# Two layers over a sequence: transposes of x on VectorE, products of the input gate on GpSimd

### What does this kernel compute?

```python
def setup_inputs(seed=0):
    # x (64, 64, 256) f32: batch, steps, features; cond_1024 (64, 256) f32
    # W_f, W_i, W_h (256, 256), b_f, b_i, b_h (256,), Wx, Wh (256, 256), b (256,), all f32
    ...

def reference(x, cond_1024, L0_cond_W_f, ..., L1_cond_b):
    def _L0_cond_ref(input_seq, initial_hidden, W_f, b_f, W_i, b_i, W_h, b_h):
        EPS = 1e-08
        forget_gate = jax.nn.sigmoid(jnp.einsum('bsd,hd->bsh', input_seq, W_f) + b_f)
        input_gate = jax.nn.sigmoid(jnp.einsum('bsd,hd->bsh', input_seq, W_i) + b_i)
        gate_sum = forget_gate + input_gate + EPS
        forget_norm = forget_gate / gate_sum
        input_norm = input_gate / gate_sum
        candidate = jnp.einsum('bsd,hd->bsh', input_seq, W_h) + b_h
        new_info = input_norm * candidate
        log_ret = jnp.log(forget_norm + EPS)
        log_cumprod = jnp.cumsum(log_ret, axis=1)
        B, _, H = log_cumprod.shape
        padded = jnp.concatenate([jnp.zeros((B, 1, H), dtype=log_cumprod.dtype), log_cumprod], axis=1)
        scaling = jnp.exp(log_cumprod[:, -1:, :] - padded[:, :-1, :])
        hidden = jnp.cumsum(scaling * new_info, axis=1)
        hidden = hidden + jnp.exp(log_cumprod) * initial_hidden[:, None, :]
        return hidden

    def _L1_cond_ref(x, h0, Wx, Wh, b):
        xp = jnp.einsum('ntd,dh->nth', x, Wx) + b
        def step(prev_h, xp_t):
            next_h = jnp.tanh(xp_t + prev_h @ Wh)
            return (next_h, next_h)
        _, h = jax.lax.scan(step, h0, jnp.swapaxes(xp, 0, 1))
        return jnp.swapaxes(h, 0, 1)
    x = x + _L0_cond_ref(x, cond_1024, L0_cond_W_f, ..., L0_cond_b_h)
    x = x + _L1_cond_ref(x, cond_1024, L1_cond_Wx, L1_cond_Wh, L1_cond_b)
    return x
```

### What does the change do?

Chunks n = 2 to 7 are transposed by VectorE in 32x32 blocks inside SBUF. The blocks reach their places by the load, which for these chunks has eight issues in pieces of 128 bytes; the result of the transpose goes to the part of `r_d` that the sigmoids of the same chunk write later, and the splits read it there. The transposes of n = 0 and 1 stay on TensorE. The input gate's products with the inverse for n = 0 to 6 are made by GpSimd, that for n = 7 by VectorE. The order of the calls on all engines is new, as are the tables that place splits and pieces of the projection between the steps; sums over the tables are the same. Left out below are renamed semaphores and waits of the same kind as those shown, the tables of pieces, and VectorE's order behind the first stage but for one hunk.

```diff
@@ -118,19 +120,23 @@
         o_stored = [sem(f"o_stored{q}") for q in range(2)]
 
 
+        def block_rows(tensor, c, q, h):
+
+            rows = tensor[h * 32:(h + 1) * 32, c * T:(c + 1) * T, :]
+            return rows.rearrange("b t (a q r) -> q b (t a) r", a=HALVES, q=4)[q]
+
         def chunk_rows(tensor, c):
             return tensor[:, c * T:(c + 1) * T, :].rearrange("b (j k) d -> j b (k d)", j=2)
 
         def pair_rows(c, j):
             return out[:, c * T:(c + 1) * T, :].rearrange("b (k j) d -> j b k d", j=2)[j]
...
         def cols(t, n=1):
             return slice(t * B, (t + n) * B)
+
+        def x_cols(n):
+
+            return ps[:, XT:XT + 2] if n < WHOLE else r_d[:, chunk_of(n) + 1]
 
         def half_cols(th):
             return cols(th * T // 2, T // 2)
...
@@ -166,11 +172,11 @@
 
         SPLIT_AFTER = [{},
                        {3: ((2, 0),), 4: ((2, 1),)},
-                       {1: ((3, 0), (3, 1))},
-                       {0: ((4, 0),), 1: ((4, 1),), 7: ((5, 0), (5, 1))},
-                       {6: ((6, 0),), 7: ((6, 1),)},
-                       {7: ((7, 0),)},
-                       {0: ((7, 1),)},
+                       {1: ((3, 0),), 2: ((3, 1),)},
+                       {0: ((4, 0),), 1: ((4, 1),), 7: ((5, 0),)},
+                       {0: ((5, 1),), 7: ((6, 0), (6, 1))},
+                       {7: ((7, 0), (7, 1))},
+                       {},
                        {}]
 
         FIRST_HALF = {0: 1, 3: 3}
...
@@ -209,12 +215,28 @@
 
         def x1_count(c, th):
             return 2 * c + th + 1 if c < 2 else 3 + c
+
+        POOLED = 7
+
+        def i_scaled(engine, n):
+
+            if n < POOLED:
+                engine.wait_ge(i_inv_ready, n + 1)
+            else:
+                engine.wait_ge(i_inv_late_ready, n - POOLED + 1)
 
         block = ctx.enter_context(nc.Block())
 
         @block.sync
         def _(sp):
             def load_x(n):
+                if n >= WHOLE:
+                    for h in range(2):
+                        for q in range(4):
+                            rows = x_rows[q * 32:(q + 1) * 32, n % 2, h * T * B:(h + 1) * T * B]
+                            sp.dma_start(rows.rearrange("b (n r) -> b n r", r=32), block_rows(x, chunk_of(n), q, h))\
+                                .then_inc(x_landed[n % 2], 16)
+                    return
                 for j in range(2):
                     sp.dma_start(x_rows[j * B:(j + 1) * B, n % 2, :], chunk_rows(x, chunk_of(n))[j])\
                         .then_inc(x_landed[n % 2], 16)
...
@@ -228,14 +250,14 @@
             sp.dma_start(wx_f[:, :, :], wx.rearrange("(a p) d -> p a d", p=P)).then_inc(wx_landed, 16)
             sp.dma_start(wh_f[:, :, :], wh.rearrange("(a p) d -> p a d", p=P)).then_inc(wh_landed, 16)
             for n in range(2, NCH):
-                sp.wait_ge(xt_in_psum, n - 1)
+                sp.wait_ge(xt_ready, n - 1)
                 load_x(n)
             for c in range(NCH - 2):
                 sp.wait_ge(o_rows_ready, c + 1)
                 for h in range(2):
                     for q in range(4):
                         rows = o_rows[q * 32:(q + 1) * 32, c % 2, h * T * B:(h + 1) * T * B]
-                        sp.dma_start(out_block(c, q, h), rows.rearrange("b (n r) -> b n r", r=32))\
+                        sp.dma_start(block_rows(out, c, q, h), rows.rearrange("b (n r) -> b n r", r=32))\
                             .then_inc(o_stored[c % 2], 16)
             sp.wait_ge(o_late_rows_ready, 2)
             for j in range(2):
@@ -267,6 +289,12 @@
                 nc.gpsimd.dma_start(x_lo[:, c].bitcast(F32), x_hi[:, c].bitcast(F32), accum_op=ALU.add)\
                     .then_inc(x_whole[c], 16)
 
+            def i_by_den(n):
+
+                pool.wait_ge(inv_ready, n + 1)
+                nc.gpsimd.tensor_tensor(q_s[:, chunk_of(n)], q_s[:, chunk_of(n)], den[:, n % RING], ALU.mult)\
+                    .then_inc(i_inv_ready, 1)
+
             def out_sum(c, th):
 
...
@@ -275,11 +303,35 @@
                 nc.gpsimd.dma_start(den[:, c % RING, :, half_cols(th)], h_t[:, c % 2, :, half_cols(th)],
                                     accum_op=ALU.add).then_inc(o_sum[c % 2][th], 16)
 
-            for c in CAND_ORDER:
-                whole_x(c)
-            for c in range(NCH - 1):
-                for th in range(2):
-                    out_sum(c, th)
+            i_by_den(0)
+            i_by_den(1)
+            i_by_den(2)
+            i_by_den(3)
+            i_by_den(4)
+            whole_x(0)
+            i_by_den(5)
+            i_by_den(6)
+            whole_x(7)
+            whole_x(6)
+            whole_x(1)
+            whole_x(2)
+            out_sum(0, 1)
+            out_sum(0, 0)
+            whole_x(3)
+            whole_x(5)
+            out_sum(1, 0)
+            whole_x(4)
+            out_sum(1, 1)
+            out_sum(2, 0)
+            out_sum(2, 1)
+            out_sum(3, 0)
+            out_sum(3, 1)
+            out_sum(4, 0)
+            out_sum(4, 1)
+            out_sum(5, 0)
+            out_sum(5, 1)
+            out_sum(6, 0)
+            out_sum(6, 1)
 
         @block.scalar
...
@@ -291,8 +343,8 @@
                     act.dma_start(bias[:, g, :], b.rearrange("(a p) -> p a", p=P)).then_inc(bias_landed, 16)
 
             def split_x(n):
-                act.wait_ge(xt_in_psum, n + 1)
-                nc.scalar.activation(x_hi[:, chunk_of(n)], ps[:, XT:XT + 2], ACT.Copy).then_inc(x_hi_ready, 1)
+                act.wait_ge(xt_ready, n + 1)
+                nc.scalar.activation(x_hi[:, chunk_of(n)], x_cols(n), ACT.Copy).then_inc(x_hi_ready, 1)
 
             def split_w(g):
...
@@ -378,30 +430,30 @@
             split_x(0)
             split_w(0)
             split_w(1)
+            sigmoids(0)
             split_x(1)
-            sigmoids(0)
+            inverses((0,))
+            nc.scalar.preload_act_table_set("sigmoid_and_others")
             split_x(2)
-            inverses((0,))
             sigmoids(1)
+            first_state()
+            split_w(2)
+            layer1_weight()
             split_x(3)
             sigmoids(2)
+            inverses((1, 2,))
             split_x(4)
-            inverses((1, 2,))
             sigmoids(3)
-            split_w(2)
-            layer1_weight()
-            first_state()
+            move_candidate(7)
             split_x(5)
             sigmoids(4)
+            inverses((3, 4,))
             split_x(6)
-            inverses((3, 4,))
             sigmoids(5)
+            move_candidate(6)
             split_x(7)
-            move_candidate(7)
             sigmoids(6)
             inverses((5, 6,))
-            move_candidate(6)
-            nc.scalar.preload_act_table_set("sigmoid_and_others")
             sigmoids(7)
             inverses((7,))
             move_candidate(1)
...
@@ -436,11 +488,17 @@
                 nc.vector.tensor_tensor(wt_lo[:, g], ps[:, WT[g]].rearrange("p (a h) -> p a h", a=HALVES),
                                         wt_hi[:, g].bitcast(F32), ALU.subtract).then_inc(wt_lo_ready, 1)
 
+            def transpose_x(n):
+
+                dve.wait_ge(x_landed[n % 2], 32 + 128 * ((n - WHOLE) // 2 + 1))
+                rows = x_rows[:, n % 2, :].rearrange("p (h t a r) -> p t h (a r)", h=2, t=T, a=HALVES)
+                nc.vector.transpose(x_cols(n).rearrange("p a (m s) -> p m a s", s=32), rows).then_inc(xt_ready, 1)
+
             def denominator(n):
                 c = chunk_of(n)
                 dve.wait_ge(gate_ready, 4 * n + 4)
                 if n >= RING:
-                    dve.wait_ge(i_inv_ready, n - RING + 1)
+                    i_scaled(dve, n - RING)
                     dve.wait_ge(u_ready, n - RING + 1)
                 nc.vector.scalar_tensor_tensor(den[:, n % RING], r_d[:, c + 1], EPS, q_s[:, c], ALU.add, ALU.add)\
                     .then_inc(den_ready, 1)
...
@@ -450,14 +508,14 @@
                 dve.wait_ge(inv_ready, n + 1)
                 nc.vector.tensor_tensor(r_d[:, c + 1], r_d[:, c + 1], den[:, n % RING], ALU.mult).then_inc(u_ready, 1)
 
-            def i_by_den(n):
+            def i_by_den_late(n):
                 dve.wait_ge(inv_ready, n + 1)
                 nc.vector.tensor_tensor(q_s[:, chunk_of(n)], q_s[:, chunk_of(n)], den[:, n % RING], ALU.mult)\
-                    .then_inc(i_inv_ready, 1)
+                    .then_inc(i_inv_late_ready, 1)
 
             def by_suffix(n):
                 c = chunk_of(n)
-                dve.wait_ge(i_inv_ready, n + 1)
+                i_scaled(dve, n)
                 dve.wait_ge(suf_steps, T * (n + 1))
                 if c in multiplied and c in PRODUCTS:
                     dve.wait_ge(w_ready, 2 * PRODUCTS.index(c) + 2)
...
@@ -645,105 +703,104 @@
             weight_split(0)
             chunk_split(0)
             weight_split(1)
+            denominator(0)
             chunk_split(1)
-            denominator(0)
+            transpose_x(2)
```

(182 more changed lines are left out.)

2 lines of the change are left out of this document (removed), and 12 rows, old and new, of the table PIECES.

### Where does the old version spend its time?

One profiled execution on the slowest core, in us unless ns is written; L12 is line 12 of the kernel. 1 busy time (PEld: TensorE's weight loads), 2 busy tenths in 40 slices (PEclk: granted clock), 3 DMA queues, 4 the chain that ended last, 5 costly groups with the idle time before them and its releaser, 6 DMA issues.

```text
span 180.7 us, 3032 instructions
## 1 busy us (share of the span) xinstructions
PE 169.9 (94%) x1107; PEld 151.7 (84%) x1107; DVE 139.3 (77%) x297; ACT 112.8 (62%) x231; POOL 24.4 (14%) x28
## 2 busy tenths in 40 slices
PE   6889999899999999999999999899999999999990
PEld 6768878668888888886898889799999999999980
DVE  0053559799999989999999999999999999840131
ACT  3218996999999899855533363635655564744450
POOL 1000000000100011233020220222202222221100
PEclk9999999999999999999999999999999999999997
DMA  4995430440060060899804214328496978849426
GB/s 113 237 270 150 120 102 14 116 118 0 4 118 0 0 116 0 160 189 190 160 4 60 39 19 62 58 42 132 75 132 106 138 110 122 137 74 152 73 50 188
DMA packets 34991, 17.84 MB, mean 99 GB/s; under 512 B 27232, under 2 KB 32800, under 8 KB 34976
## 3 DMA queue, kind: packets, MB, share of 16 engines
q0 software_dynamic: 4960, 7.87, 26.7%
q1 hardware_dynamic: 28928, 9.77, 25.0%
q10 hardware_dynamic: 1088, 0.00, 0.4%
HBM read 5.57 MB, written 4.19 MB: 54 GB/s over the span
## 4 chain that ended last, share of the span: by engine, by line
PE 68%; ACT 14%; DVE 10%; issue 3%; DMA 2%; SPq 0%
PE ps L1100 33%; PE ps L1071 10%; PE ps L958 6%; PE ps L964 6%; PE ps L960 6%; PE ps L1079 4%; PE ps L949 4%; ACT den L318 3%; DMA x_rows<-in_x 2%; DVE suf L484 2%; ACT den L321 2%; ACT L315 2%; ACT x_hi L295 2%; ACT L310 1%; DVE r_d L451 1%
## 5 line engine op out<-in xcount | busy, mean ns | idle before, releaser
L1100 PE MATMUL ps<-h_t,wh_f 128*128 128x128 f32 x504 | 69.5, 279 | 1.5 <-ACT h_t L346 1.4
L1100 PEld LDWEIGHTS ps<-h_t,wh_f 128*128 128x128 f32 x504 | 62.4, 191 | 4.8 <-ACT h_t L346 3.6
L346 ACT ACTIVATE h_t<-ps,bias 128x64 f32<-128x64 f32 x112 | 32.7, 315 | 40.2 <-PE ps L1100 36.6
L958 PE MATMUL ps<-x_hi,wt_lo 128*128 128x512 f32 x96 | 38.2, 398 | 1.3 <-ACT r_d L310 0.7
L960 PE MATMUL ps<-x_hi,wt_hi 128*128 128x512 f32 x96 | 37.4, 390 | 0.0
L964 PE MATMUL ps<-x_lo,wt_hi 128*128 128x512 f32 x96 | 29.7, 391 | 0.0
L275 POOL DMA_DIRECT2D den<-h_t x14 | 16.7, 1195 | 64.8 <-ACT h_t L346 64.8
L958 PEld LDWEIGHTS ps<-x_hi,wt_lo 128*128 128x128 f32 x96 | 18.0, 188 | 5.6 <-issue 2.1
L964 PEld LDWEIGHTS ps<-x_lo,wt_hi 128*128 128x128 f32 x96 | 17.9, 188 | 4.1 <-DVE x_lo L431 0.3
L960 PEld LDWEIGHTS ps<-x_hi,wt_hi 128*128 128x128 f32 x96 | 18.0, 188 | 3.5
L552 DVE SCALAR_TENSOR_TENSOR r_d<-r_d 128x128 f32<-128x128 f32 x64 | 18.1, 283 | 0.2
(11 more groups left out here) (71 smaller groups left out, 221.0 us busy)
## 6 DMA issues: line engine op xcount, KB each, us to landing
x_rows<-in_x SPq DMA_DIRECT2D x16, 256.0 KB, 4.0
x_lo<-x_hi POOLq DMA_DIRECT2D x8, 512.0 KB, 5.0
den<-h_t POOLq DMA_DIRECT2D x14, 256.0 KB, 4.0
out_x<-x_rows SPq DMA_DIRECT2D x50, 64.0 KB, 2.2
out_x<-x_rows SPq DMA_DIRECT2D x2, 256.0 KB, 3.7
out_x<-x_rows SPq DMA_DIRECT2D x2, 192.0 KB, 2.7
h_t<-in_L_cond_W_f SPq DMA_DIRECT2D x1, 256.0 KB, 4.5
h_t<-in_L_cond_W_i SPq DMA_DIRECT2D x1, 256.0 KB, 6.2
```

The source lines that it names most:

```text
L346: nc.scalar.activation(h, z, ACT.Tanh, bias=bias[:, 3, a:a + 1]).then_inc(h_ready, 1)
L958: last = nc.tensor.matmul(to, w_lo[:, dk, rows], x_hi[:, c, dk], start=dk == 0, stop=False, skip_group_check=True)
L1100: return nc.tensor.matmul(bank[:, :, cols(t // 2)], wh_f[:, dk, a * P:(a + 1) * P], twice, start=False, stop=dk == 1, skip_group_check=True)
```

### What were the times without the change?

| what | value |
|---|---|
| median of three runs | 182.83 us |
| time of the profiled execution | 182.59 us |
| its span in the profile | 180.7 us |
| TensorE matmuls busy | 169.9 us (94%) |
| VectorE busy | 139.3 us (77%) |
| ScalarE busy | 112.8 us (62%) |
| GpSimd busy | 24.4 us (14%) |
| granted TensorE clock, mean | 0.993 |
| loads of x: 16 issues of 256 KB | 4.0 us from issue to landing (median) |
| stores of blocks in 128-byte pieces: 64 KB an issue | 2.2 us from issue to landing (median) |

### What happened to the run time?

The kernel now needs 9.1% more time.

The changed kernel takes 199.56 us (median of four runs, 198.03 to 199.88) against 182.79 us of the kernel before: slower by 16.8 us, a ratio of 1.091 with a 95% interval of 1.0858 to 1.0962. Its profiled execution took 199.69 us, with a span of 197.7 us and a mean granted clock of 0.948 (0.993 before).

What follows compares the result with a forecast made beforehand. VectorE closes the first stage. It loses seven scalings (8.5 us) and gains six transposes (7.4): 1.1 us net, plus 2.5 from order makes 3.6, of which 2.5 is booked: 182.8 - 2.5 = 180.3 us, range 177.3 to 184.0.

Steps and rivals of the forecast that it cites:

- the first stage closes on VectorE: Gates, ratios, candidates and suffix products, up to about 86 us, end with VectorE's sum; earlier hand-over reaches the end nearly whole.
- VectorE's six transposes: In the first stage VectorE gains six transposes of x, priced by its transposes of the output: 6 x 1.24 = 7.4 us.
- 2.5 us of gain: At the end of the kernel: 2.5 us booked of 1.1 + 2.5 = 3.6 us, as ScalarE has little idle time.
- two of the transposes: Those of chunks 2 and 3 go into VectorE's 4.5 us idle from 20 to 30 us, taking 2.5 us from the crowded part.
- The loads in 128-byte pieces: Loads of x for the transposes on VectorE: eight issues a chunk, 2.2 us to landing, nothing charged.
- time in hand: First stage: the seven products on GpSimd can wait, as most are read only by later multiplications.
- the named way to the other side: First stage: VectorE slowed beside GpSimd's seven products, 1.22 us each, 8.5 us in all, giving 188.8 us; half gives 184.6.

### Why was the prediction wrong?

**Main cause.** While a GpSimd product of 128x1024 float32 elements ran, a VectorE instruction with two inputs in SBUF that came behind it was held until GpSimd was done. A suffix step (128x128 elements) of 0.29 us took 2.37 us. Six suffix steps and one sum of the gates were held so, and this cost VectorE 14.9 us in the first stage, whose end VectorE sets. With nothing but the seven products moved to GpSimd the kernel took 193.7 us against 182.4; with all of the change but these products left out, 179.8; with the whole change, 199.6.

**What bounds the place: right.** The prediction said that the first stage closes on VectorE and that its delay goes nearly whole into the end. The stage ended 15.5 us later, the kernel 16.8.

**The work moved: right in size.** It took VectorE's six transposes for 7.4 us; they took 7.4. It booked 2.5 us of gain if GpSimd's work cost VectorE nothing; the kernel in which GpSimd has no such work gained 2.6, and its VectorE was busy for 8.2 us of the ten from 20 to 30, where it had been 5.5, as the prediction had placed two of the transposes. The loads in 128-byte pieces were charged nothing: they took 2.5 us from issue to landing, and this same kernel, which has them, is faster than the one before.

**The step that failed: the products on GpSimd as free.** The prediction gave them "time in hand", since their results are read late. That is so, no instruction waited for one of them; but it asks only when the result is needed, not what the instruction keeps from others while it runs. The hindrance was the named way to the other side, with 188.8 us as its worst, counted as one scaling (1.22 us) for each product. What each cost was nearly the length of GpSimd's own instruction: 14.9 / 7 = 2.1 us of stalls, for a product that takes 2.43 us at its shortest. The price should have been that of the slower engine's instruction, not of VectorE's. At 14.9 us for 8.5 the same sum gives 182.8 - 2.5 + 14.9 = 195.2 us, outside the range that was given.

**What followed and was not in the sum.** Between 195.2 and the 199.6 measured lie some 4 us. Beside the kernel without the products, VectorE stood idle for 2.7 us more in the first stage, and what is left behind the stage took 1.6 us more. The chain of waits shows a way to such a loss: the split of x came late behind the held suffix steps, TensorE stood idle for 3.3 us, and its next matmuls took 0.43 us each instead of 0.23, at a granted clock of 0.70 from 40 to 50 us and 0.72 from 60 to 70. TensorE's busy time is 173.9 us where the same matmuls took 165.0 in the kernel without the products. How much of the 4 us is the clock alone was not measured apart.

**The transposes with the new order were no gain of their own.** With the products back on VectorE and the transposes kept, the kernel took 187.2 us, 4.7 more than before. The transposes took about 5 us of work off TensorE (busy for 169.9 us before, and for 165.0 with the transposes moved and the products left out), which does not set the end of the stage, and brought 7.4 to VectorE, which does. This kernel's order was not tuned for it, so that a part of the 4.7 may be order.

What the Trainium skill says on this agrees for the whole products. Its page "SBUF — State Buffer", section "SBUF: two separate sides", describes the pair of ports that VectorE and GpSimd share as an exclusive lock which the one that starts first has for its whole instruction, also where the VectorE instruction has two SBUF inputs and the GpSimd one reads SBUF. The trace agrees: 2.37 us for a step of 0.29 behind a product, and in the other direction a product of 3.43 us where `ratio` had started 0.06 us earlier, against 2.43 at the shortest. With each product cut into eight instructions the measurement gives less than the whole instruction: a step behind a piece of at least 0.46 us took only 0.43 to 0.45 us, 0.15 more than alone, so that VectorE was held for less than the piece's recorded time. The Trainium skill's page "GPSIMD Engine Reference", section "3.1 Elementwise — side-by-side cycle accounting", gives about 2.6 cycles an element for a tensor_tensor; at the page's 1.2 GHz an estimate from it is 1024 x 2.6 / 1.2 = 2.2 us, and the trace has 2.43.

### What carries over to other kernels?

Before elementwise work goes from VectorE to GpSimd, ask what VectorE does meanwhile. If those are instructions with two inputs in SBUF, count GpSimd's full time for the work (2.1 us of loss for each product here) and not VectorE's (1.22 us) as added to VectorE, so that the move loses even though GpSimd stood idle. Cutting each product into eight instructions lowered the loss to 1.2 us, about what VectorE takes for the product itself: that kernel took 188.0 us in its one run, against 187.2 with the products on VectorE. So it limits the harm and gains nothing.

The busy share hides such a loss, as the held time counts as busy: VectorE's was 77% before and 77% after. Look for instructions of one line and shape whose mean or longest time grew; a group of short, dependent steps shows it at once (289 to 514 ns here).

### What did the runs show of the hardware?

- Who starts first goes first: `ratio`, 0.05 us ahead of the product, kept its 1.24 us, and such a product took up to 3.43 us, 1.0 more than the shortest; a `ratio` that came 1.1 us behind the start of a product took 3.41 us. GpSimd's start is the trace's, and a wait at its beginning counts as part of the instruction.
- Only VectorE's instructions with two inputs were seen held: a transpose of 128x1024, with one input, kept its 1.23 us beside the pieces of a product cut in eight, while a ratio there took 1.48 instead of 1.22. Beside a whole product no transpose ran in these kernels.
- The holding is for each GpSimd instruction, and it doesn't fill the instruction's recorded time when that is short: with pieces of 128 columns at 0.64 us each, suffix steps of 0.29 us took 0.43 to 0.45 us and none over 0.55. With this the kernel took 188.0 us in one run, instead of 199.6, while GpSimd was busy with the products for 36.0 us instead of 20.1. That was not expected: had each piece held VectorE for its whole time, the total should have stayed within 4 us of 199.6.
